# Round 15 and the last layer of a recommendation tower: Gram product ahead of the projections, last layer with one moving column

## The diff under test

In round 15 the Gram product moves ahead of both projections of round 14 on TensorE; on ScalarE the square of round 14's first half moves behind the root of the row norms; on VectorE the row norms of round 15 come ahead of the first sum of squares of round 14. The mix comes ahead of the linear product 0 of chunk 2, and products 1 to 4 of that chunk stand together behind the dots of round 14. The last layer has h2 as the stationary operand (128 features by 128 samples) and one column of w3 moving, so its result is 128 partitions by 4 columns of PSUM instead of one row of 512. The products of chunks 0 to 2 stand together ahead of the first top layer of chunk 3. One copy on ScalarE takes all of the result to y_out; VectorE's copy is gone. The output in DRAM is 128 by 4, turned on the host.

```diff
-        y_early_ps = quad_ps
-        y_last_ps = dots_ps[0:1, 0:P]
+        y_ps = quad_ps[:, 0:CHUNKS]
-        y_out = sb("y_out", [1, B])
+        y_out = sb("y_out", [P, CHUNKS])
 # SyncE
-            sp.wait_ge(y_early_done, 1)
             sp.wait_ge(y_done, 1)
             sp.dma_start(out, y_out[:]).then_inc(out_done, 16)
 # TensorE
-            def top_3(to, first, number):
-                at = slice(P * first, P * (first + number))
+            def top_3(chunk):
                 for c in range(H2 // P):
-                    mm = pe.matmul(to, w3_sb[:, c:c + 1], h2_sb[:, c, at], start=(c == 0), stop=(c == H2 // P - 1))
+                    mm = pe.matmul(y_ps[:, chunk:chunk + 1], h2_sb[:, c, samples(chunk)], w3_sb[:, c:c + 1],
+                                   start=(c == 0), stop=(c == H2 // P - 1))
                 return mm
             last = SLOTS - 1
             turn(last)
+            quad(last)
             project(last - 1, 0)
-            quad(last)
             project(last - 1, 1)
             dots(last - 2)
+            mix(last)
             linear(CHUNKS - 2, range(0, 1))
-            mix(last)
-            linear(CHUNKS - 2, range(1, 2))
             project(last, 0)
             project(last, 1)
             dots(last - 1)
-            linear(CHUNKS - 2, range(2, KZ))
+            linear(CHUNKS - 2, range(1, KZ))
             dots(last)
...
             turn_o(CHUNKS - 1)
             pe.wait_ge(h2_early_ready, CHUNKS - 1)
-            top_3(y_early_ps[0:1, 0:2 * P], 0, 2)
+            for chunk in range(CHUNKS - 1):
+                top_3(chunk)
             top_1_last()
             top_2_last()
-            top_3(y_early_ps[0:1, 2 * P:3 * P], 2, 1).then_inc(top_early_done, 1)
             pe.wait_ge(h2_ready, 1)
             pe.wait_ge(h2_ready_dve, 1)
-            top_3(y_last_ps, CHUNKS - 1, 1).then_inc(top_done, 1)
+            top_3(CHUNKS - 1).then_inc(top_done, 1)
 # ScalarE
             save_cols(last)
             save_z(last - 3)
-            square(last - 1, 0)
             place_x(last - 1)
             relu_2_early(1)
             root_n(last)
+            square(last - 1, 0)
             square(last - 1, 1)
...
             act.wait_ge(top_done, 1)
-            act.copy(y_out[:, samples(CHUNKS - 1)], y_last_ps).then_inc(y_done, 1)
+            act.copy(y_out[:], y_ps).then_inc(y_done, 1)
 # VectorE
             variance_n(last)
+            norm_n(last)
             variance_p(last - 1, 0)
-            norm_n(last)
             variance_p(last - 1, 1)
...
-            dve.wait_ge(top_early_done, 1)
-            dve.tensor_copy(y_out[:, 0:P * (CHUNKS - 1)], y_early_ps[0:1, 0:P * (CHUNKS - 1)]).then_inc(y_early_done, 1)
 # DRAM and host
-    args.append(nc.dram_tensor("out_dram", (1, B), F32, kind="ExternalOutput").ap())
+    args.append(nc.dram_tensor("out_dram", (P, CHUNKS), F32, kind="ExternalOutput").ap())
-    y[order, 0] = r.results[0]["out_dram"].reshape(-1)
+    y[order, 0] = r.results[0]["out_dram"].T.reshape(-1)
```

More of the change, by code:

```diff
@@ L257, in tower @@
             sem(n) for n in ("h1_done", "h1_ready", "h2_done", "h2_ready", "h2_ready_dve", "top_done", "y_done"))
-        early_done, early_added, h1_early_ready, h2_early_done, h2_early_ready, top_early_done, y_early_done = (
-            sem(n) for n in ("early_done", "early_added", "h1_early_ready", "h2_early_done", "h2_early_ready",
-                             "top_early_done", "y_early_done"))
+        early_done, early_added, h1_early_ready, h2_early_done, h2_early_ready = (
+            sem(n) for n in ("early_done", "early_added", "h1_early_ready", "h2_early_done", "h2_early_ready"))
         block = ctx.enter_context(nc.Block())
```

## The computation

```python
x = layer_norm(dense_t @ Wd.T, gd, bd)
y = layer_norm(einsum('bnd,ed->bne', sparse_t, Ws), gs, bs)
y = layer_norm(einsum('bne,pn->bep', y, Wsi), gsi, bsi)        # 26 features -> 32
T = concatenate([x[:, None, :], swapaxes(y, 1, 2)], axis=1)    # 33 x 128
Z = einsum('bnd,bmd->bnm', T, T)
out = layer_norm(Z[:, TRIL_I, TRIL_J] @ Wl.T, gl, bl) * mask   # 384 of 512 in use
h = concatenate([out, r_dense_t], axis=1)
h = maximum(h @ W_top1 + b_top1, 0.0)      # 768 -> 512
h = maximum(h @ W_top2 + b_top2, 0.0)      # 512 -> 256
y = h @ W_top3                             # 256 -> 1
```

## Where the time went without the edit

| | us |
|---|---|
| median of 3 executions | 201.54 (201.09 to 202.51) |
| profiled execution, its own time | 203.35 |
| span of that profile | 201.5 |
| TensorE busy in the span | 154.8 |
| VectorE busy | 99.7 |
| ScalarE busy | 90.3 |
| GpSimd busy | 101.1 |
| mean granted clock of TensorE | 0.949 |

### Its profile

The page is one execution under the profiler, slowest core; times in us unless marked ns, Lnnn a source line. Parts: engine busy times, 40 slices in busy tenths (PEclk is TensorE's granted clock), DMA queues, the critical chain, the costliest instruction groups (busy, mean ns, idle before and its releaser), DMA issues.

```text
span 201.5 us, 4178 instructions
## 1 busy us (share of the span) xinstructions
PE 154.8 (77%) x1644; PEld 101.3 (50%) x1644; DVE 99.7 (49%) x192; ACT 90.3 (45%) x225; POOL 101.1 (50%) x113
## 2 busy tenths in 40 slices
PE   0593779679498876588778686898686869997996
PEld 0332535454455544454475474545655655656574
DVE  2472948648228737463375462543745634652001
ACT  2623255456025484633574445335643436532251
POOL 4777474747473747574747574856574730000000
PEclk9999699999669999799999998899999987999999
DMA  5613414135010116311111163110110540006000
GB/s 160 239 26 78 108 35 115 37 108 201 17 28 13 25 31 148 56 26 20 23 20 23 20 154 57 28 31 13 26 23 20 135 76 3 0 16 144 16 0 0
DMA packets 20260, 11.58 MB, mean 57 GB/s; under 512 B 12945, under 2 KB 17681, under 8 KB 20242
## 3 DMA queue, kind: packets, MB, share of 16 engines
q1 hardware_dynamic: 16226, 7.83, 14.6%
q0 software_dynamic: 3328, 3.41, 8.8%
q10 hardware_dynamic: 688, 0.08, 0.3%
HBM read 9.15 MB, written 2.16 MB: 56 GB/s over the span
## 4 chain that ended last, share of the span: by engine, by line
PE 55%; issue 19%; DMA 8%; POOL 7%; ACT 4%; DVE 4%; SPq 0%; DVEq 0%; ACTq 0%; POOLq 0%
PE proj_ps L474 10%; PE mix_ps L440 9%; PE o_ps L488 8%; POOL e_rows L373 7%; PE dots_ps L465 6%; PE quad_ps L451 5%; DMA e_rows<-table_dram,rows_sb 4%; PE turn_ps L432 3%; PE o_turn_ps L515 3%; PE o_ps L422 2%; PE o_turn_ps L526 2%; DMA z_dram<-z_mine 2%; DMA small_sb<-small_dram 1%; ACT o_sq L727 1%; DMA z_pairs<-z_dram 1%
## 5 line engine op out<-in xcount | busy, mean ns | idle before, releaser
L373 POOL DMA_INDIRECT e_rows<-table_dram,rows_sb x104 | 100.2, 964 | 61.7 <-PE dots_ps L465 27.9
L440 PE MATMUL mix_ps<-mixw_sb,e_unit 128*128 128x192 f32 (+4 forms) x128 | 22.6, 321 | 17.4 <-issue 12.6
L882 DVE TENSOR_TENSOR e_prod<-quad_ps,e_rows 128x384 f32<-128x384 f32 (+1 forms) x16 | 9.5, 591 | 51.2 <-PE quad_ps L451 47.1
L474 PE MATMUL proj_ps<-f_sb,proj_w 128*128 128x512 f32 x60 | 34.5, 660 | 0.0
L440 PEld LDWEIGHTS mix_ps<-mixw_sb,e_unit 128*128 128x128 f32 x128 | 19.6, 195 | 26.1 <-issue 19.3
L465 PE MATMUL dots_ps<-feats 128*32 128x33 f32 x1024 | 18.3, 202 | 15.8 <-issue 15.7
L465 PEld LDWEIGHTS dots_ps<-feats 128*32 128x32 f32 x1024 | 13.9, 111 | 25.5 <-issue 23.4
L451 PEld LDWEIGHTS quad_ps<-gram,e_cols 128*128 128x128 f32 x104 | 15.6, 218 | 12.8 <-ACT e_cols L673 9.5
L680 ACT COPY f_sb<-mix_ps 64x512 f32<-64x512 f32 x32 | 18.5, 579 | 6.8 <-PE mix_ps L440 4.6
L873 DVE TENSOR_REDUCE var_p<-y_sq 128x16 f32<-128x512 f32 x32 | 20.5, 677 | 1.6 <-ACT y_sq L665 1.6
L665 ACT ACTIVATE y_sq<-proj_ps 128x512 f32<-128x512 f32 x30 | 17.7, 588 | 7.5 <-PE proj_ps L474 4.7
(11 more groups left out here) (142 smaller groups left out, 170.9 us busy)
## 6 DMA issues: line engine op xcount, KB each, us to landing
z_dram<-z_mine SPq DMA_DIRECT2D x4, 512.0 KB, 3.2
e_rows<-table_dram,rows_sb POOLq DMA_INDIRECT x104
w_sb<-w_dram SPq DMA_DIRECT2D x2, 512.0 KB
wl_sb<-wl_dram SPq DMA_DIRECT2D x2, 512.0 KB
w_sb<-w_dram SPq DMA_DIRECT2D x1, 768.0 KB
dense_sb<-dense_t_dram SPq DMA_DIRECT2D x1, 512.0 KB, 4.1
wl_sb<-wl_dram SPq DMA_DIRECT2D x1, 256.0 KB
z_pairs<-z_dram SPq DMA_DIRECT2D x4, 64.0 KB, 2.0
```

What stands on the lines that cost most here:

```text
L373: pool.indirect_dma_start(out=e_rows[:, chunk, t, D * ab:D * (ab + 1)], out_offset=None, in_=table, in_offset=bass.IndirectOffsetOnAxis(ap ...
L440: mm = pe.matmul(mix_ps[:, PR * at:PR * (at + number)], e_unit[:, t, :], mixw_sb[:, t, lo:lo + number, :].rearrange("k b p -> k (b p)"), s ...
L474: pe.matmul(proj_of(s, ab), proj_w[:], f_sb[:, q % 2, ab, :], start=True, stop=True).then_inc(projected, 1)
L882: dve.tensor_tensor(e_prod[:, 0:2 * nt, :].rearrange("p a d -> p (a d)"), quad_ps[:, 0:P * nt], e_rows[:, chunk, t0:t0 + nt, :].rearrange( ...
```

## Measured

The edit cost 0.76% of the run time.

| | before | after |
|---|---|---|
| median, us (37 executions each, side by side) | 202.69 (200.84 to 205.83) | 204.16 (202.47 to 206.28) |
| profiled execution's own time / span, us | 203.35 / 201.5 | 204.78 / 203.0 |
| TensorE busy, us | 154.8 | 155.6 |
| mean granted clock | 0.949 | 0.946 |

The ratio after to before is 1.0076, with a 95% interval of 1.0053 to 1.0099: the change costs about 1.5 us of 202.69. A later repeat of 12 executions, beside 23 of the kernel before, gave 1.0048 (1.0014 to 1.0081), about 1.0 us of 200.77. The chip has a slower state that some executions fall into; ratios leave those out, so they need not be the quotient of the medians.

A forecast was written before the change was run, and what follows sets the result against it. TensorE's weights and matmuls were taken to set the end of round 15, so only its idle time counts. Terms +0.1, -0.1, -0.1, -0.25 and +0.3 us sum to about -0.05, giving 201.4 us, range 200.4 to 202.6.

The forecast's parts named there:

- new order of round 15: Round 15 on TensorE: 0.13 us idle won, a hole costing about 0.25 us put in; net +0.1 us.
- a gain of 0.35 us at the last product: Tail: chunk 2's product leaving it, -0.1 us, and the last product with one column moving, -0.25 us.
- products of the last layer ahead of the first top layer: Kernel end: early products, 1.02 us from 192.81, held top_1_last until 193.76 with o_sb ready at 193.62; -0.1 us.
- from the first top layer to the issue of the store: Tail: chunk 2's product no longer before the last product, -0.1 us; last product shorter, -0.25 us.
- output store in 128 pieces: Kernel end: 128 pieces of 16 bytes instead of one row; +0.3 us for issue and landing.
- the hole: TensorE, round 15: Gram product waits for e_cols about 0.5 us at clock 0.50, costing about 0.25 us.
- the unit rows and the last features: Round 15: e_unit moves forward by about 1 us, the last features by perhaps as much; no product removed.
- The last product: Tail on TensorE: 0.60 us becomes 0.35 with one column moving behind a full weight load; -0.25 us.
- the 0.1 us forecast from moving that product away: Tail: chunk 2's product leaves; h2 ready at 198.88, last product started at 199.03; -0.1 us.
- The strongest way to slower: Wait at 166 us keeps clock at 0.50 about 3 us more, scattered store costs 0.6 us more; then 203.7 us.

## Review

### Why the prediction was wrong

The prediction was 201.4 us, no change; the kernel became slower by 1.5 us in the main comparison (ratio 1.0076, 1.0053 to 1.0099) and by 1.0 us in a later repeat (1.0048, 1.0014 to 1.0081). About 1.15 us of the miss against the 204.16 us is no effect of the change: the kernel before itself had a median of 202.69 us in that comparison, not the 201.54 of its three first executions.

The cause is three small costs and one small gain. The largest cost is the new order of round 15, +0.5 us: with the Gram product directly behind the turn, TensorE stands idle for 0.57 to 0.65 us until ScalarE has copied the turned rows, a wait that a projection covered before. Then come chunk 2's product ahead of the first top layer, +0.4 us, and the store in 128 pieces, +0.3. Each is read between the same marks in several traces.

Three steps of the prediction failed: it priced that idle time at half its length, it put the one-column products ahead of the first top layer at nothing, and it saw a gain of 0.35 us at the last product where 0.2 came, from something else.

| term, us | forecast | measured |
|---|---|---|
| new order of round 15 | +0.1 | +0.5 |
| products of the last layer ahead of the first top layer | -0.1 | +0.4 |
| from the first top layer to the issue of the store | -0.35 | -0.2 |
| output store in 128 pieces | +0.3 | +0.3 |
| sum | -0.05 | +1.0 |

From the last dots to the last turn of o (the normed output of the linear layer), between the first two terms, all nine traces take 13.14 to 13.30 us, so no term of this size is missing there. The timed runs of the two halves fit: the new last layer with the old order had a ratio of 1.0035 (1.0005 to 1.0065), about 0.7 us, and the new order with the old last layer 1.0028 (0.9993 to 1.0063), about 0.6 us.

**Order of round 15, the largest term.** The prediction said that TensorE sets the pace there and not the row norms: right. With the last features ready at 178.39 us, the dots start at 179.10, when the linear products end. It also saw the hole, the idle time of about half a microsecond between the turn and the Gram product. The step that failed is its price, a quarter of a microsecond because "what it displaces runs later at 1.00". That took the low clock of one trace for a property of the place. In the three traces with the old order the granted clock in round 15 was 0.50 for 3.4 us once and 1.00 twice; in all five with the new order it was 1.00. What the hole would cost in a low stretch no run shows. At 1.00, from the turn to the dots, the old order takes 12.27 and 12.34 us and the new one 12.77 to 12.91; TensorE is busy for 12.25 and 12.20 us of 12.34 and 12.85. The difference, 0.5 us, is the hole of 0.57 to 0.65 us less the idle time that it saves. The ratio of the new order alone doesn't exclude zero; the cost rests on the traces.

The prediction also had the unit rows and the last features come about 1 us earlier. That failed too, though nothing in the sum hung on it. Because the Gram product needs the copy to e_cols, it can't start much earlier without the projection ahead of it: at a clock of 1.00 it started 1.12 to 1.19 us behind the turn without the projection and 1.24 and 1.25 with it. So the unit rows had little to gain, and the last features were ready 12.21 and 12.29 us behind the turn in the old order and 12.06 to 12.14 in the new one. In the trace that the prediction had, with the clock at 0.50 there, the Gram product started 2.40 us behind the turn (165.11 to 167.51), which made the move look worth more.

Nor is the hole a fault of one line. With the projection put back ahead of the Gram product and the mix still early, the stretch was 12.86 us: the unit rows were done no later (4.44 us behind the turn against 4.47), TensorE came to the mix sooner, and the mix waited 0.84 us for them. The old order fills both waits, the first with a projection and the second with a linear product. The Gram product first with the linear product left ahead of the mix was not run. I had expected putting the projection back to win 0.5 us.

**Products ahead of the first top layer.** The prediction counted only that the old 1.02 us would no longer hold the first top layer, and let 12 instructions with one moving column pass for free. They took 1.36 us, 0.113 us each, while instructions with 128 moving columns and 128 columns of weights in the first top layer come every 0.112 us (12 in 1.34). The weight load sets the spacing: the loads of the 12 are busy all that time. The first top layer started 1.94 us behind the turn of o in place of 1.54. With chunk 2's product moved back behind the second top layer it was 1.50 us, and the moved product cost nothing there. So the swap of operands was even, eight instructions in 0.91 us for the old four with 256 moving columns in 0.95, and the loss came from where chunk 2's four instructions were put. The forecast gain of 0.1 us for a first top layer that no longer waits was not there either: 1.50 us against 1.54. The Trainium skill, "TensorE: Matmul & The Clock Gate", section "LDWEIGHTS (loading the stationary operand)", says that a load takes its number of columns divided by 1.2, in ns, whatever the number of rows. For 128 columns that is an estimate of 107 ns, and the trace, with 113 ns per instruction, agrees nearly (single loads are recorded with 186 to 192 ns and overlap).

**The last product.** Estimated at 0.35 us in place of 0.60, it took 0.58. The forecast spoke of one full weight load; the trace shows four, which take 0.52 us from 199.56. It starts 0.15 us after VectorE has written h2 (199.44 to 199.59). Before, with chunk 2's product just ahead of it, it started at the same distance (198.88 to 199.03), so the 0.1 us forecast from moving that product away was never there to win. What was won behind the first top layer, 0.2 us in every trace, comes at the copy: 0.16 us for 128x4 against 0.26 for 1x128, and 0.19 us in place of 0.35 from its start to the issue of the store.

**The store.** The forecast of +0.3 us held. Stores one behind the other took 1.14 us from one row and 1.43 us in 128 pieces of 16 bytes from 128 partitions; 0.12 us of the difference is the issue (0.23 against 0.35). At the end of the kernel the row took 1.5 to 1.6 us from issue to the end of the span in three traces, one of them the changed kernel with a row of constants stored in place of the result, and the 128 pieces took 1.8 us in four of five. The first trace of the changed kernel had 2.6 us from issue to the end, with a landing after 2.2 us; the four others with the same store had their landing after 1.4. Where those 0.8 us come from stays open; they stand in one trace, and I had taken them for the main cause until the chain of stores was measured. They may be part of why the main comparison shows 1.5 us and the repeat 1.0; the two intervals overlap. The terms above sum to 1.0, just under the lower end of the main comparison's interval (0.0053 of 202.69, 1.07 us), so up to half a microsecond of that comparison stays unexplained.

The Trainium skill, "DMA: Bandwidth & Descriptors", section "Anatomy of one DMA — SWDGE (gpsimd) path", puts the fixed cost of a DMA at about 2.0 us, fitted to transfers issued from GpSimd. The stores here, issued from SyncE, took 1.14 and 1.43 us until the next could be issued; for these the measurement decides.

The strongest way to slower that the prediction named, a low clock prolonged by the new wait, was not seen: the clock was 1.00 at and behind the hole in all five traces with the new order. None of them had the hole in a low stretch, so what would follow there is not shown.

### What to carry to other kernels

Before one engine's order is changed, list what each piece covers. Look also at what a moved piece itself waits for: ahead of the projection the Gram product started only about 0.1 us earlier. If an engine is busy throughout a stretch, bringing forward work with a longer chain of waits wins nothing, and takes away the cover of a wait elsewhere. A float32 product with 128 columns of weights costs its loads (0.113 us an instruction with 1 column moving, 0.112 with 128), so swapping operands to have one column moving saved nothing here, and putting such loads ahead of the critical product delayed it. Price a hole at the full clock unless several traces show the clock low in the same place.

### What the runs showed of the hardware

- Small stores are steady when measured in a chain where each waits for the last: 16 of them, 1.14 to 1.15 us (2 KB from one partition) and 1.43 to 1.44 us (128 x 16 bytes) from issue to issue. A single one in a trace was once 0.8 us longer to its landing.
- The low stretch of the granted clock, 3.4 to 3.6 us at about 0.50, does not fall at the same place of the same work in every trace. Of nine traces, one (the kernel before) had it from the turn of round 15 on, from about 165 to 168.4 us; six had it begin 8 to 10 us ahead of that turn, as from 157.2 to 160.8 us in the changed kernel with the turn at 166.25; two had none within 25 us of it. In the kernel before it made one round longer (13.86 against about 12.3 us in the same order) by as much as the whole change cost in the main comparison.
